# Cross attention in 32-column tiles: weights transposed in place on VectorE, values laid out block-diagonally

**Profiler page.** The page is one execution under the profiler, slowest core; times in us unless marked ns, Lnnn a source line. Parts: engine busy times, 40 slices in busy tenths (PEclk is TensorE's granted clock), DMA queues, the critical chain, the costliest instruction groups (busy, mean ns, idle before and its releaser), DMA issues.

```text
span 922.7 us, 27929 instructions
## 1 busy us (share of the span) xinstructions
PE 799.2 (87%) x9592; PEld 624.2 (68%) x9592; DVE 632.3 (69%) x2233; ACT 680.0 (74%) x2235; POOL 527.0 (57%) x762
## 2 busy tenths in 40 slices
PE   6977888888887999998788899998897999998886
PEld 4655555665665777775556778765665789788776
DVE  2755667667676698876496587787776776766565
ACT  3975888887878869868679668889887786683421
POOL 6567666467578755557767432385577344365231
PEclk9988999999989999999899999999999999999999
DMA  8853211111132436212103265222051346758786
GB/s 231 254 144 94 59 48 47 49 47 47 48 130 73 147 94 185 78 47 76 53 24 130 59 190 168 78 65 75 25 176 36 98 131 179 229 174 246 237 280 189
DMA packets 73241, 109.33 MB, mean 118 GB/s; under 512 B 9232, under 2 KB 53392, under 8 KB 72976
## 3 DMA queue, kind: packets, MB, share of 16 engines
q1 hardware_dynamic: 69264, 99.68, 36.6%
q0 software_dynamic: 3840, 7.87, 2.8%
HBM read 92.04 MB, written 15.48 MB: 117 GB/s over the span
## 4 chain that ended last, share of the span: by engine, by line
PE 35%; DVE 20%; ACT 13%; POOL 12%; issue 11%; DMA 7%; SPq 1%; POOLq 0%; DVEq 0%; ACTq 0%
PE bank L1229 6%; PE bank L1237 5%; PE bank L1124 5%; ACT P L1272 4%; PE bank L1117 3%; POOL rows L1043 3%; PE bank L1137 3%; DMA yb<-made,row 3%; PE bank L1184 3%; ACT PT L1283 3%; DVE P L1405 2%; DVE heads L1428 2%; DMA bias<-hT 2%; PE bank L1086 2%; ACT P L1275 2%
## 5 line engine op out<-in xcount | busy, mean ns | idle before, releaser
L1124 PE MATMUL bank<-cst,P 128*128 128x128 f32 x1024 | 160.0, 284 | 20.1 <-ACT P L1272 10.6
L1283 ACT COPY PT<-bank 128x512 f32<-128x512 f32 x256 | 151.1, 598 | 21.0 <-PE bank L1124 19.7
L1124 PEld LDWEIGHTS bank<-cst,P 128*128 128x128 f32 x1024 | 116.6, 144 | 59.9 <-issue 28.5
L1272 ACT ACTIVATE P<-P,nmax 128x257 f32<-128x257 f32 x256 | 132.9, 523 | 20.6 <-DVE nmax L1405 20.3
L1275 ACT ACTIVATE P<-bank,nmax 128x257 f32<-128x257 f32 x256 | 124.1, 491 | 25.4 <-DVE nmax L1409 24.7
L1405 DVE CUSTOM_DVE_ANT_0 P<-bank,maskb 128x257 f32<-128x257 f32 x256 | 111.9, 477 | 21.8 <-PE bank L1117 21.8
L1409 DVE TENSOR_REDUCE nmax<-bank 128x1 f32<-128x257 f32 x256 | 96.5, 414 | 26.5 <-PE bank L1117 26.4
L1117 PE MATMUL bank<-KT,spread 32*128 32x257 f32 x1024 | 93.0, 433 | 24.6 <-ACT P L1275 4.7
L1237 PE MATMUL bank<-blob,hT 128*128 128x128 f32 x648 | 91.9, 282 | 8.5 <-DVE hT L1576 7.1
L1229 PE MATMUL bank<-xgT,blob 128*128 128x128 f32 x704 | 93.7, 278 | 5.0 <-issue 4.3
L1229 PEld LDWEIGHTS bank<-xgT,blob 128*128 128x128 f32 x704 | 85.1, 192 | 9.6 <-issue 8.0
(11 more groups left out here) (149 smaller groups left out, 1823.0 us busy)
## 6 DMA issues: line engine op xcount, KB each, us to landing
blob<-blob_in SPq DMA_DIRECT2D x58, 578.0 KB, 4.7
blob<-blob_in SPq DMA_DIRECT2D x46, 384.0 KB, 3.9
ctxT<-ctx_in SPq DMA_DIRECT2D x32, 512.0 KB, 3.8
maskb<-bias SPq DMA_DIRECT2D x52, 129.0 KB, 2.8
xg<-rows SPq DMA_DIRECT2D x88, 64.0 KB, 3.0
made<-yt SPq DMA_DIRECT2D x88, 64.0 KB
bias<-hT SPq DMA_DIRECT2D x13, 129.0 KB, 3.0
hT<-mask_in SPq DMA_DIRECT2D x13, 128.5 KB, 2.6
```

The source lines that it names most:

```text
L1124: ins = nc.tensor.transpose(ps[:, k * 128:k * 128 + 128], P[s][:, 2 * m + k // 2, (k % 2) * 128:(k % 2) * 128 + 128], ident)
L1272: nc.scalar.activation(P[s][:, m, :], P[s][:, m, :], ACT.Exp, bias=nmax[s][:, m:m + 1], scale=-1.0, accum_out=sums[s][:, m:m + 1]).then_in ...
L1283: nc.scalar.copy(PT[:, where, m % 2 * 512:m % 2 * 512 + 512], ps[:, :]).then_inc(pt_done[s], 1)
```

**Timings so far.**

| what | value |
|---|---|
| time, median of 3 runs | 922.73 us (920.21 to 923.67) |
| the profiled execution | 924.59 us, its span 922.7 us |
| mean granted clock of TensorE | 0.972 |
| PE busy | 799.2 us (87%), 9592 matmul records |
| DVE busy | 632.3 us (69%) |
| ACT busy | 680.0 us (74%) |
| POOL busy | 527.0 us (57%) |
| each of the four masked sums of `norm`, DVE | 345 to 351 ns |
| the reciprocal of the 16 sums, DVE | 249 ns |
| a copy of a 128x512 value tile, ACT | 593 ns |

**Task.**

```python
q = split_heads(layernorm(x) @ W_q.T + b_q)        # 16 heads of 8, 32 tokens
k = split_heads(ctx @ W_k.T + b_k)                 # 257 context rows
v = split_heads(ctx @ W_v.T + b_v)
attn = softmax(einsum('bhqd,bhkd->bhqk', q, k) * scale, axis=-1)
out = einsum('bhqk,bhkd->bhqd', attn, v)
x = x + merge_heads(out) @ W_o.T + b_o
```

**Modification.** The weights are no longer transposed by TensorE. VectorE transposes each item's four tiles (1,024 columns) in place, in blocks of 32x32 (`ttrans`), so the rows of a block are 32 context rows of one head. The values are projected in 32-column tiles (`vproj`: 128 small matmuls a job in place of 8) and copied by ScalarE, 8 copies a job in place of 2, into a buffer that holds zeros off the diagonal (`VX`, two buffers used in turn). `pv` becomes 128 products of 32 columns a job in place of 32 products of 128 columns. The tail is 16 more products of a matrix built by POOL (`w9`), and one product (`spread9`) puts the sums beside the outputs, so that `norm` is a reciprocal and a multiplication. The output weights of the cross attention are taken in their plain order. The buffers of transposed weights go away, the ring of expert weights has 4 buffers in place of 5, and VectorE clears `VX`, `X9` and `Z` before all its other work. The durations in `step_parts` are changed to match, the step order is found anew, and all the priorities have new values (those numbers are left out here).

```diff
@@ -40,7 +40,8 @@
 BIG = 1e9
 LOWEST = 3.0e38
 STREAMS = 3
-PTS = 5
+PTS = 1
+NVX = 2
 PAIRS = GB // 2
 NJ = 2 * NG
...
@@ -70,13 +71,13 @@
 GMAX = max(b - a for _, a, b, _ in PARTS)
 TMAX = max(tiles_in(p) for p in range(NP))
 NM = 3
-NW, NX, NXT, NH, NTH, NY, NR = 5, 4, 3, 3, 2, 4, 2
+NW, NX, NXT, NH, NTH, NY, NR = 4, 4, 3, 3, 2, 4, 2
 BLOB = (768, 1156)
 
 
...
@@ -100,7 +101,7 @@
 SCATTERED = 2.9
 TO_PE = 0.07
 MM, TR = 0.227, 0.1125
-TILED = {"scores": 1, "pv": 2, "vself": 2, "spv": 2}
+TILED = {"scores": 1, "pv": 2, "vself": 2, "spv": 2, "vproj": 2, "vtails": 2}
 SWITCH = 0.1
 OF_PARTS = ("sort", "wload", "xload", "tT", "tup", "tdown", "ystore")
...
         "lnT": ((POOL, .79), (PE, TR + .02), (VACT, .16)), "qproj": ((PE, MM + .03), (VACT, .26)),
         "bq": ((POOL, 1.01),), "scores": ((PE, .56),), "soft": ((DVE, .41 - .075 * l), (VACT, .5 - .04 * l)),
-        "ptrans": ((PE, 4 * TR + .03), (VACT, .47)), "pv": ((PE, .935),),
-        "sel": ((DVE, .53), (POOL, .42)), "norm": ((DVE, .5 if m else 1.83),),
+        "ttrans": ((DVE, 1.2),), "pv": ((PE, 1.6 if m else 1.1),),
+        "sel": ((DVE, .53),), "norm": ((DVE, .5),),
         "oproj": ((PE, MM + .05), (DVE, .21)), "qk": ((PE, 2 * MM + .02), (VACT, .26), (POOL, 1.03)), "kself": ((VACT, 1.37),),
         "vself": ((PE, .29), (VACT, 1.07)), "lines": ((PE, 3 * MM), (VACT, .38), (POOL, 1.59)),
...
@@ -608,7 +611,7 @@
 
         ctxT = each("ctxT", [128, GB * KM])
         ctx_tail = sb("ctx_tail", [128, NG * GB])
-        ktail, vtail = sb("ktail", [128, 2, NG * GB]), sb("vtail", [128, 2, NG * GB])
+        ktail, X9 = sb("ktail", [128, 2, NG * GB]), sb("X9", [128, 2, DH, NG * GB])
         maskb = each("maskb", [128, GB, SK + 1], I32)
 
...
 
         KT = each("KT", [128, GB, SK])
-        V = each("V", [128, 2 * GB, 128])
+        VX = sb("VX", [128, NVX, GB * 8 * NGR, J, DH])
         VB = each("VB", [128, U, J, DH])
 
         st6 = each("st6", [128, 6])
         mv = each("mv", [128, 2])
...
@@ -634,6 +636,8 @@
 
 
         spread = each("spread", [128, 512])
+        xn = [t[:, 0:D] for t in spread]
+        W9 = [t[:, :].rearrange("p (b a d) -> p b a d", b=GB, d=DH) for t in spread]
         BQ = [t[:, :].rearrange("p (b j s) -> p b j s", b=GB, j=J) for t in spread]
         P = each("P", [128, U, SK])
...
@@ -653,12 +657,9 @@
         kbias = sb("kbias", [128, 2, NGR])
 
         nmax = each("nmax", [128, U])
-        sums = each("sums", [128, U])
-        rsum = each("rsum", [128, U])
-        PT = sb("PT", [128, PTS, 1024])
-        PTH = PT[:, :, :].rearrange("p w (g k j s) -> p w g k j s", g=NGR, k=2, j=J)
+        Z = each("Z", [128, GB * (32 + NGR)])
         heads = each("heads", [128, 4, GB, S])
-        On, tailp, inverse, weight = [[t[:, k, :, :] for t in heads] for k in range(4)]
+        On, sumsT, inverse, weight = [[t[:, k, :, :] for t in heads] for k in range(4)]
         rows_in = heads[STREAMS - 1][:, :, :, :].rearrange("p k b s -> p (k b s)")
 
         p4 = [over_weights(s, 0, 128, 1, 512)[:, 0, 0:384].rearrange("p (k c) -> p k c", k=4) for s in range(STREAMS)]
...
@@ -1001,12 +1001,15 @@
                         qs[s][:, 0:128].rearrange("p (b s) -> p b s", b=GB).unsqueeze(2).broadcast_to((128, GB, J, S)),
                         c("head_n" if (kind, l) == ("bq", 0) else "head_q").unsqueeze(1).unsqueeze(3).broadcast_to((128, GB, J, S)),
                         ALU.mult).then_inc(bx_done[s], 1)
-                elif kind == "sel":
-
-                    pool.wait_ge(sel_step[s], at(i, 3, 2))
-                    pool.wait_ge(tails_done, 2 * l + 2)
-                    nc.gpsimd.tensor_tensor(tailp[s], weight[s], vtail[:, l, GB * g:GB * g + GB].unsqueeze(2).broadcast_to((128, GB, S)),
-                                            ALU.mult).then_inc(tail_done[s], 1)
+                elif kind == "w9":
+
+                    pool.wait_ge(vtails_done, l + 1)
+                    for k in range(NGR):
+                        wait_full(pool, ("scores", n, GB - 1), k)
+                    nc.gpsimd.tensor_tensor(
+                        W9[s], X9[:, l, :, GB * g:GB * g + GB].rearrange("p d b -> p b d").unsqueeze(2).broadcast_to((128, GB, NGR * J, DH)),
+                        c("mask9").unsqueeze(1).unsqueeze(3).broadcast_to((128, GB, NGR * J, DH)),
+                        ALU.mult).then_inc(w9_done[s], 1)
                 elif kind == "lines":
 
                     base = i0 * 6
...
@@ -1088,19 +1090,26 @@
                 elif kind == "vproj":
 
                     pe.wait_ge(ctx_in[s], i * 16 + 16)
-                    for k in range(4):
-                        a = (4 * m + k) * 128
-                        ins = nc.tensor.matmul(ps[:, k * 128:k * 128 + 128], ctxT[s][:, a:a + 128], w(f"v{l}"),
-                                               start=True, stop=True)
+                    for k in range(16):
+                        a = (16 * m + k) * 32
+                        for j in range(J):
+                            ins = nc.tensor.matmul(ps[32 * j:32 * j + 32, k * 32:k * 32 + 32], ctxT[s][:, a:a + 32],
+                                                   w(f"v{l}")[:, 32 * j:32 * j + 32], start=True, stop=True, tile_position=(0, 32 * j))
                     ins.then_inc(full, 1)
                 elif kind == "tails":
 
-                    nc.tensor.matmul(ps[:, 0:NG * GB], w(f"k{l}"), ctx_tail[:, :], start=True, stop=True)
-                    nc.tensor.matmul(ps[:, NG * GB:2 * NG * GB], w(f"v{l}"), ctx_tail[:, :], start=True,
-                                     stop=True).then_inc(full, 1)
+                    nc.tensor.matmul(ps[:, 0:NG * GB], w(f"k{l}"), ctx_tail[:, :], start=True, stop=True).then_inc(full, 1)
+                elif kind == "vtails":
+
+                    values = w(f"v{l}").rearrange("c (j g d) -> c j d g", j=J, g=NGR)
+                    for d in range(DH):
+                        for j in range(J):
+                            ins = nc.tensor.matmul(ps[32 * j:32 * j + NGR, NG * GB * d:NG * GB * d + NG * GB], values[:, j, d, :],
+                                                   ctx_tail[:, :], start=True, stop=True, tile_position=(0, 32 * j))
+                    ins.then_inc(full, 1)
                 elif kind == "lnT":
                     pe.wait_ge(xn_done[s], at(i, 3, m + 1))
-                    nc.tensor.transpose(ps[:, 0:128], xnall[:, g, :] if m == 2 else xn[s][:, :], ident).then_inc(full, 1)
+                    nc.tensor.transpose(ps[:, 0:128], xnall[:, g, :] if m == 2 else xn[s], ident).then_inc(full, 1)
                 elif kind == "qproj":
                     pe.wait_ge(xnT_done[s], at(i, 3, 1))
                     nc.tensor.matmul(ps[:, 0:128], w(f"q{l}"), xnT[s][:, :], start=True,
...
                     if m == 0:
                         wait_empty(pe, step)
-                        pe.wait_ge(v_done[s], at(i, 2, 2))
                     for b in (2 * m, 2 * m + 1):
-                        for k in range(2):
+                        for k in range(8):
                             for g in range(NGR):
-                                ins = nc.tensor.matmul(ps[32 * g:32 * g + 32, 128 * b:128 * b + 128],
-                                                       V[s][:, 2 * b + k, 32 * g:32 * g + 32],
-                                                       PTH[:, place_of[n, b][0], :, k, g, :],
-                                                       start=(b == 0 and k == 0), stop=(b == GB - 1 and k == 1),
-                                                       skip_group_check=True, tile_position=(0, 32 * g))
-                    ins.then_inc(pv_done[s], 1)
+                                ins = nc.tensor.matmul(ps[32 * g:32 * g + 32, 32 * b:32 * b + 32],
+                                                 VX[:, n % NVX, (8 * b + k) * NGR + g, :, :], P[s][:, NGR * b + g, 32 * k:32 * k + 32],
+                                                 start=(b == 0 and k == 0), stop=False, skip_group_check=True, tile_position=(0, 32 * g))
+                    if m == 0:
+                        ins.then_inc(pv_done[s], 1)
+                    else:
+                        pe.wait_ge(sel_step[s], at(i, 2, 2))
+                        pe.wait_ge(w9_done[s], i + 1)
+                    for b in range(GB) if m else ():
+                        for g in range(NGR):
+                            nc.tensor.matmul(ps[32 * g:32 * g + 32, 32 * b:32 * b + 32], W9[s][:, b, NGR * g:NGR * g + NGR, :],
+                                             weight[s][:, b, :], start=False, stop=False, skip_group_check=True, tile_position=(0, 32 * g))
+                    if m:
+                        nc.tensor.matmul(ps[:, 128:256], c("spread9"), sumsT[s], start=False, stop=True,
+                                         skip_group_check=True).then_inc(pv_done[s], 1)
                 elif kind == "oproj":
-                    pe.wait_ge(on_done[s], at(i, 7, 2 * m + 5))
```

(108 more changed lines are left out.)

114 lines of the change are left out of this document (57 added, 57 removed).

**After the run.** The kernel now needs 36.3% more time.

The changed kernel takes 1258.45 us (median of 4 runs, 1252.99 to 1259.54) where the one before takes 922.44 us (median of 4 runs): a ratio of 1.363, 95% interval 1.359 to 1.368. It is 336 us slower. The profiled execution has a span of 1255.7 us.

What follows compares the result with a forecast made beforehand. No single engine was taken to bound the attention part; PE and ACT were fullest in its middle. The busiest engine falls 26 us, from 799 to 773, about half of which shows, giving 908 us, range 882 to 937.

Steps and rivals of the forecast that it cites:

- what the small products cost TensorE: Per cross attention, 128 value products cost 2.2 to 3.8 us and 145 weight products 2.5 to 4.3, at 17 to 30 ns each.
- about 700 us: PE busy time, down from 799 us: 3 us net off per cross attention, near 100 us in all.
- VectorE's load: In cross attention, DVE gains four transposes and a reciprocal, net 4.4 us each; busy time 632 to about 773 us.
- fall from 680 to 642 us: ACT busy time: 8 copies of 598 ns go, values take 8 copies instead of 2; 1.2 us less per cross attention.
- half of the 26 us: The busiest engine goes from 799 to 773 us; about half of that difference shows in the kernel's time.
- The gain from shorter chains: One PE-to-ACT round trip and eight bank fills fewer per attention group shorten chains; no separate size given.
- The way to the other side: DVE full through the middle delays score maxima, small products cost their upper bound: 940 us; slower had chance 0.29.

**Why the prediction was wrong.**

**The main cause.** TensorE's instructions do not arrive fast enough for bursts of small products. With these products merged into a few wide ones, in the same tiles and with the same columns, and all else kept, the changed kernel took 1037.5 us in place of 1258.5, where the kernel before takes 922.4: 221 of the 336 us. Adding instructions alone to the kernel before, by splitting its weight products in four with the tiles taken in turn, made it 70 us slower (991.8 us), with 38.9 us of standstill by "issue" (nothing that the profile shows is awaited) ahead of that group's instructions, where there had been 0.5. In the changed kernel the instruction queue carries 189 packets of 16 KB in place of 80, and they never begin less than 3.3 us apart, while a burst can use 238 instructions in 1.0 us. Bursts near each other use up what is at hand, and TensorE (PE) stands still until the next packet is in, for 1.97 us at 195 us of the trace. In all, 98 of its idle stretches, 168.5 us together, end between 1.15 and 1.6 us after such a packet has landed; in the kernel before that is 1.4 us, in the one with the products merged 5.1 us, in the one with the products split 54.4 us. Merging also does away with weight loads, but a cost of the loads themselves would not wait for packets. The Trainium skill, in "Runtime: NRT & Kernel Launch", section "Instruction fetch mechanics", says that each engine's instruction memory is refilled in blocks of 16 KiB, 256 instructions, and that the cost of crossing a block is mostly hidden. The trace agrees on the block (47208 matmuls and weight loads over 189 packets) and not on the cost for this stream.

**The step that failed: what the small products cost TensorE.** The prediction priced a small product at 17 to 30 ns, from steps of 16 of them, multiplied by 128 and 145 per attention, and had nothing for a wait on instructions. As busy time the price holds: 4096 products of either kind were busy for 97.0 and 112.1 us, 24 and 27 ns each, and in a burst that is rightly supplied, at full clock, 209 records, about 104 products, run in 2.03 us, 19 ns each. The wait is what it left out: PE was idle for 135 us ahead of the instructions of these two groups, where it had been idle for 4 us ahead of the two groups that they replace. A rate read from a burst of 64 instructions was carried to bursts of 256, four per attention, without asking whether the instructions come as fast. The count was there to be seen: 9592 matmul records and as many weight loads before, and 28024 instructions more by the change.

**The clock was left out of the sum.** PE was forecast to be busy for about 700 us; it was 905.8, and besides that idle for 350 of 1255.7 us, where it had been idle for 124. The small products were no dearer in busy time than forecast, so the excess is elsewhere. The prediction took the granted clock of 0.972 as given. It fell to 0.793: by these means and the two levels, an estimate is that TensorE stood at the lower one for 520 us of 1256, where it had been 52 of 923. Five kinds of unchanged PE work (scores, key projections, self-attention scores, both expert products) went from 420.8 to 494.4 us busy, 73.6 us more for the same columns. The order of events is in the trace: clock 1.00 through the burst and the standstill, 0.50 in the stretch from 198 us. The Trainium skill, in "TensorE: Matmul & The Clock Gate", section "HAM oscillation — how this bites in real kernels", tells of a kernel that waits for transfers between pieces of work: TensorE falls back to half clock and starts the next piece cold. By that, part of the loss is this follow-up cost, and the trace agrees. How large a part, no run here separates, since both shrank when the products were merged: PE's idle time from 350 to 236 us, its busy time from 905.8 to 796.0, with the clock at 0.859. So even with the products merged PE did not come near 700 us.

**VectorE's load.** Its terms were sized rightly: transposes of 1.2 to 1.4 us forecast and 1231 ns measured, 773 us of busy time forecast and 770.5 measured. What was wrong is that a mere shift of the busiest engine, from PE at 799 us to VectorE (DVE) at 773, was taken to be worth a gain of half of the 26 us. (Half of 26 off 922 is 909 and not the forecast 908, and 773 us at 82% busy are 943 and not 940; neither matters here.) With the supply problem taken away, the kernel still is 115 us slower than before. With VectorE's transposes cut to a quarter, the fixed order gave only 14 us, but with orders searched alike for both loads, 986.6 us stand against 1045.1: 58 us, for about 100 us less of VectorE work. That is for the load and the order together. A sum of busy time on the fullest engine did not show this. In the kernel with the products merged PE waits for DVE at the scores and the output projections, with PE 77% and DVE 74% busy.

**ScalarE.** It was forecast to fall from 680 to 642 us and was busy for 689.2. The new copies cost about what was forecast (256 of 575 ns). The busy times of its groups did fall, from 862 to 808 us when added up, but the groups overlapped by 119 us in place of 182. Why they overlap less is not shown; that they wait more may be it. A saving in a sum of durations is not one in busy time.

**The gain from shorter chains.** One round trip between PE and ACT and eight bank fills less per attention were to give the gain. If they give anything it does not show: all forms of the changed kernel, the merged one included, are slower than the one before. The way to the other side that the prediction named, a full DVE that delays the score maxima, with small products at their upper bound, was put at 940 us. That is the right direction, but by another mechanism than the one that cost most.

**What is left open.** Some 64 us that neither the instruction supply nor the load that was taken off VectorE explains (986.6 against 922.8 us). They go with a granted clock of 0.870. VectorE's clearing of the value buffer at the start stands in the chain that ended last, with 5.1 us in the kernel with the products merged. Giving TensorE of that kernel the removed work back as filler raised the clock to 0.899 and the time by 72 us, and a second step order gave 1045.1 us in place of 1037.5. The smaller number of buffers for values and expert weights and the longer run of four copies on ScalarE were not tried.

**What to carry to other kernels.**

Count an engine's instructions in the densest burst as well as its columns: here 256 instructions for TensorE came no faster than once in 3.3 us, so products of 19 ns that take four instructions each (two matmuls, two weight loads) had next to no idle time ahead of them in steps of 16, in the kernel before (0.0 and 5.2 us for two such groups), and starved in repeated steps of 64 (135 us for the two groups). Work taken from a TensorE that is 87% busy does not turn into time by itself: here its gaps grew, the clock fell from 0.972 to 0.793, and the rest of its work got dearer (420.8 to 494.4 us for five unchanged kinds). When a change moves load to an engine that was in the middle of every chain, price the chain, not only that engine's busy sum.

**What the runs showed of the hardware.**

- TensorE's instruction packets of 16 KB began at least 3.3 us apart in the changed kernel (189 packets) and in the kernel before with its products split (128 packets), though one took only about 1.0 us to land. The standstills of TensorE inside its bursts ended 1.2 to 1.5 us after a landing.
- Small products that keep turning over the four column tiles took 93.6 us for 4096 of them; with four in a row in one tile the same took 178.8 us, and the whole kernel 1019.7 in place of 991.8 us (one run each).
